# The buffer of the row maxima's parts widened from 24 to 128 columns

### Which function is being tuned?

```python
scores = jnp.einsum('bhqd,bhkd->bhqk', q, k) * scale
attn = jax.nn.softmax(scores, axis=-1)
o = jnp.einsum('bhqk,bhkd->bhqd', attn, v)
o = o.transpose(0, 2, 1, 3).reshape(b, s, D) @ Wo[i] + bo[i]
```

### Which lines change?

The buffer `mparts` has 128 columns instead of 24 for each half of a sequence. The 104 columns that GpSimd never writes are set to zero once, and the turning takes all 128 columns as its weights and writes all 128 rows of the bank. ScalarE still copies the first 24 rows. It is done in both places where such maxima are turned.

```diff
-    nmax, mparts, mT = sb("nmax", [P, 2, 2, H]), sb("mparts", [P, 2, 2, 3 * H], BF16), sb("mT", [P, 2, S], BF16)
+    nmax, mparts, mT = sb("nmax", [P, 2, 2, H]), sb("mparts", [P, 2, 2, P], BF16), sb("mT", [P, 2, S], BF16)
...
         pool.memset(r.share[:, :], 1.0 / S)
+        pool.memset(mparts[:, :, :, 3 * H:], 0.0)
...
-                ins = pe.transpose(bank[0:3 * H, qt * P:(qt + 1) * P], mparts[:, b, qt, :], m.identb[:, :])
+                ins = pe.transpose(bank[:, qt * P:(qt + 1) * P], mparts[:, b, qt, :], m.identb[:, :])
...
-    m.mparts = sb("mparts", [P, 2, 2, 3 * H], BF16)
+    m.mparts = sb("mparts", [P, 2, 2, P], BF16)
...
-                    ins = pe.transpose(bank[0:3 * H, qt * P:(qt + 1) * P], m.mparts[:, b, qt, :], m.identb[:, :])
+                    ins = pe.transpose(bank[:, qt * P:(qt + 1) * P], m.mparts[:, b, qt, :], m.identb[:, :])
...
         def _(pool):
+            pool.memset(m.mparts[:, :, :, 3 * H:], 0.0)
             pool.wait_ge(sem["i_ids_ready"], 1)
```

### Where does the old version spend its time?

The page is one execution under the profiler, slowest core; times in us unless marked ns, Lnnn a source line. Parts: engine busy times, 40 slices in busy tenths (PEclk is TensorE's granted clock), DMA queues, the critical chain, the costliest instruction groups (busy, mean ns, idle before and its releaser), DMA issues. The chain is left out here.

```text
span 1115.5 us, 21061 instructions
## 1 busy us (share of the span) xinstructions
PE 980.4 (88%) x7350; PEld 707.9 (63%) x7350; DVE 606.8 (54%) x1802; ACT 593.6 (53%) x1332; POOL 425.6 (38%) x620
## 2 busy tenths in 40 slices
PE   2499999999999998635896999996899999997898
PEld 1256666666666665323685667775688888885564
DVE  4366766666667664126354111116277777784773
ACT  4166676676666665316534543325455555543476
POOL 6326777776667666548003000014400000037200
PEclk9689999999999999866698899998799999996899
DMA  4755444645564440010100011010000010006841
GB/s 131 166 106 131 94 93 100 149 111 108 108 143 94 93 96 9 1 33 0 46 3 9 20 30 38 19 34 1 20 11 11 11 54 15 1 1 146 205 96 37
DMA packets 54416, 71.82 MB, mean 64 GB/s; under 512 B 9476, under 2 KB 46624, under 8 KB 50464
## 3 DMA queue, kind: packets, MB, share of 16 engines
q1 hardware_dynamic: 53160, 67.33, 26.0%
q0 software_dynamic: 1152, 3.15, 1.2%
HBM read 48.96 MB, written 17.56 MB: 60 GB/s over the span
## 5 line engine op out<-in xcount | busy, mean ns | idle before, releaser
L2231 DVE TENSOR_REDUCE t_nmax<-banks 128x2 f32<-128x512 f32 x256 | 166.6, 685 | 90.9 <-PE banks L2041 83.7
L2160 ACT ACTIVATE t_probs<-banks 128x512 f32<-128x512 f32 x256 | 144.9, 592 | 80.1 <-PE banks L2063 79.0
L2041 PE MATMUL banks<-t_packed 96*128 96x256 bf16 x512 | 91.3, 279 | 15.3 <-DMA t_packed<-t_qk_pairs 12.8
L2319 POOL TENSOR_SCALAR xhat<-t_rbuf,mv,rstd 128x128 f32<-128x128 f32 x128 | 100.1, 795 | 3.4
L2063 PE MATMUL banks<-t_packed 120*128 120x256 bf16 x512 | 92.6, 278 | 9.1 <-DMA t_packed<-t_mT 8.6
L2041 PEld LDWEIGHTS banks<-t_packed 96*128 96x128 bf16 x512 | 46.7, 99 | 57.7 <-issue 27.2
L858 ACT ACTIVATE hid<-banks,b 128x512 f32<-128x512 f32 x64 | 43.5, 686 | 69.0 <-PE banks L763 68.3
L2063 PEld LDWEIGHTS banks<-t_packed 120*128 120x128 bf16 x512 | 46.4, 99 | 48.2 <-issue 21.2
L1192 ACT ACTIVATE l_probs<-banks,l_shift 128x256 f32<-128x256 f32 x128 | 59.4, 472 | 28.2 <-DVE l_shift L1233 25.5
L2076 PE MATMUL banks<-t_probs,t_v 128*32 128x256 f32 x1024 | 72.9, 389 | 0.5 <-ACT t_probs L2160 0.5
L901 DVE SCALAR_TENSOR_TENSOR acc<-banks,gates,acc 128x128 f32<-128x128 f32 (+1 forms) x72 | 20.1, 342 | 97.8 <-PE banks L783 97.8
(11 more groups left out here) (374 smaller groups left out, 2091.1 us busy)
## 6 DMA issues: line engine op xcount, KB each, us to landing
t_qk_pairs<-t_parts SPq DMA_DIRECT2D x32, 384.0 KB, 2.5
t_packed<-t_qk_pairs SPq DMA_DIRECT2D x32, 384.0 KB, 5.3
t_packed<-t_qk_pairs SPq DMA_DIRECT2D x32, 256.0 KB, 5.9
t_packed<-t_qk_pairs SPq DMA_DIRECT2D x32, 128.0 KB, 6.7
w<-in_L_ffn_w SPq DMA_DIRECT2D x16, 256.0 KB, 2.7
t_packed<-t_mT SPq DMA_DIRECT2D x32, 96.0 KB
g_qk_pairs<-g_parts SPq DMA_DIRECT2D x8, 384.0 KB, 5.1
g_packed<-g_qk_pairs SPq DMA_DIRECT2D x8, 384.0 KB, 5.0
```

Source lines behind the costliest of these rows:

```text
L2041: ins = pe.matmul(m.mbank[:, n % 3, i * S:(i + 1) * S], m.packed[0:MROW, 0, p, h, c + qt * P:c + (qt + 1) * P], m.packed[0:MROW, 1, p, h, ...
L2160: act.activation(m.probs[:, n % 6, :], m.sbank[:, n % 2, :], ACT.Exp).then_inc(sem["probs_ready"], 1)
L2231: dve.tensor_reduce(m.nmax[:, b, u // 4, 2 * hp:2 * hp + 2], m.mbank[:, n % 3, :].rearrange("p (i k) -> p i k", i=2), AX.X, ALU.max, negat ...
L2319: ins = pool.tensor_scalar(m.xhat[:, k, i, :], m.rbuf[:, k, i, :], m.mv[:, k, i, 0:1], m.rstd[:, k, i:i + 1], ALU.subtract, ALU.mult)
```

### How long did it take before?

| | before |
|---|---|
| time, median of 3 runs | 1120.76 us (1116.46 to 1120.85) |
| span of the profiled execution | 1115.5 us |
| PE busy | 980.4 us (88%) |
| PEld busy | 707.9 us (63%) |
| DVE busy | 606.8 us (54%) |
| ACT busy | 593.6 us (53%) |
| POOL busy | 425.6 us (38%) |
| mean granted TensorE clock | 0.925 |

### What was expected?

TensorE was taken to bound the middle of the token layers; 2.9 + 0.7 - 0.7 us, not all on the path, gave about 2.5 us less: 1118.3 us, range 1114.0 to 1122.0.

### Faster or slower?

New time over old: 0.9969, so close to no change.

| | before | after |
|---|---|---|
| time, median of 20 runs each, same chip | 1118.11 us | 1115.07 us |
| ratio of the times | | 0.9969, 95% interval 0.9958 to 0.9981 |
| span of the profiled execution | 1115.5 us | 1110.2 us |
| PE busy | 980.4 us | 973.0 us |

The kernel is faster by about 3.5 us (0.0031 of 1118.11; by the interval 2.1 to 4.7 us). The two profiled executions lie 5.3 us apart; single executions of one kernel are spread over 6 to 9 us, so the size of the gain is read from the ratio, and its place from the profiles.

The account below looks back on a forecast made before the run.

Parts of the forecast that it names:

- TensorE sets the pace in the middle of the token layers: From 130 to 160 us TensorE is busy all 30.00 us, other engines 20.99 to 21.73; time leaving it leaves the kernel.
- The gap in front of the turnings goes away: Ahead of each narrow pair, 0.09 us vanishes: 2.9 us in the token layers, at most 0.7 in the last attention.
- Nothing is lost on the way out: After the narrow pair the next product starts 0.21 us later, 0.105 us per turning, so no loss there.
- Not all is on the path: At the stage's ends and in the last attention, only part of the time leaving TensorE leaves the kernel; about 2.5 us.
- Longer loads of weights cost at most 0.7 us: At the turnings, loads of 128 bf16 columns take 99 ns against 90, costing at most 0.7 us if not hidden.
- The zeroing on GpSimd is hidden: Added zeroing stands ahead of GpSimd's first wait; GpSimd is busy only 20.85 of the first 40 us.
- The slower outcome: Gap stays, loads cost 0.7 us, upset order some 4 us more: 1125.5 us; slower by over 0.5% had chance 0.07.

### Why was the prediction right, and where it was not?

**The cause.** The main cause of the gain of 0.31% is that TensorE no longer stands still around the turnings of the maxima, its transposes of the row maxima's parts. With 24 columns of weights it lost about 0.09 us in front of each pair and again about 0.09 us behind it; with 128 columns both are gone. With the wide buffer kept and only the turning made narrow again, the ratio to the kernel before was 1.0005 and both gaps were back. From the first to the last turning of the token layers, kernels with 24 or 64 columns took 392.0 to 392.4 us, and those with 72 or 128 took 388.3 to 389.9 us, as long as no step was moved. What decides is the number of columns of weights, with a step between 64 and 72: at 64 the gaps were whole (0.32 us from two score products to the turnings, 0.24 us from there to the next product), at 72 they were gone (0.23 and 0.12 us), although the loads of 72 columns are the longest of the four widths, 114 ns each.

The Trainium skill, "TensorEngine Tiling (Array Packing)", sections Available Configurations and Key Properties, lists 128x32 and 128x64 as modes of their own beside 128x128 and says that a change of mode, not of the tile alone, drains the engine. By that rule, the traces agree: 24 and 64 columns cost about 0.09 us each way, 72 and 128 nothing. That the lost time is the engine's emptying is the reading of the Trainium skill; the runs show the width at which it comes and goes.

A place in the last attention of the kernel before shows it from another side. Its PE timeline, start and busy time:

```profile
1065.66 0.38 PE L1530 MATMUL banks<-g_packed 96*128 96x256 bf16 x2
1065.98 0.23 PE L1538 MATMUL banks<-identb,g_mparts 128*24 128x128 bf16 x1
1065.99 0.42 PE L1568 MATMUL banks<-g_probs,g_v 128*32 128x256 f32 x3
1066.04 0.22 PE L1538 MATMUL banks<-identb,g_mparts 128*24 128x128 bf16 x1
1066.09 0.59 PE L1568 MATMUL banks<-g_probs,g_v 128*32 128x256 f32 x5
1066.62 0.39 PE L1530 MATMUL banks<-g_packed 96*128 96x256 bf16 x2
```

And the changed kernel at the same step:

```profile
1061.26 0.38 PE L1531 MATMUL banks<-g_packed 96*128 96x256 bf16 x2
1061.48 0.28 PE L1539 MATMUL banks<-identb,g_mparts 128*128 128x128 bf16 x2
1061.68 0.64 PE L1569 MATMUL banks<-g_probs,g_v 128*32 128x256 f32 x8
1062.25 0.39 PE L1531 MATMUL banks<-g_packed 96*128 96x256 bf16 x2
```

Here the narrow turnings stood beside the product of the probabilities with the values, which has 32 columns of weights. The two ran into each other with no gap between them, and the whole took 0.96 us from one score product to the next; wide, it takes 0.99 us, because the gap now lies between the turnings and the narrow product. This one pair gained nothing.

**Point by point.**

- TensorE sets the pace in the middle of the token layers, and time that leaves it there leaves the kernel: right in the main. From 130 to 160 us it is busy for 30.00 of 30.00 us in both kernels. The lead of the changed kernel, the time by which its turnings start earlier, grows from 0.5 to 4.2 us over these layers: 3.7 us of the 5.4 us that were freed there.
- The gap in front of the turnings goes away, 0.09 us per pair: right; from four wide turnings to the maxima's, 0.53 us became 0.44 us.
- Nothing is lost on the way out: wrong, and this is the step that failed. The 0.21 us from the pair's start to the next product were read as two turnings of 0.105 us. The pair's own busy time said otherwise: 0.28 us for two turnings of 0.22 us each puts the second 0.06 us behind the first, so that about 0.09 us of the 0.21 were standing still. With 128 columns the 0.21 us became 0.12 us in the token layers; at the place near the end from which the 0.21 us had been read it stayed at 0.20 us, and the loads behind had 0.4 us of idle time put down to ScalarE's exponential. Summed over the token layers from 60 us on, the intervals from the product ahead to the turnings shrank by 2.3 us and those from the turnings to the product behind by 3.1 us: 5.4 us freed, where 2.9 were forecast.
- Not all is on the path: right, but not at the places named, the ends of the stage and the last attention: the loss that the traces show lies in the middle of the token layers. Behind every second pair of turnings stand four score products and then the second product of the feed-forward network, which waits for ScalarE's last piece of the hidden layer. Arriving 0.2 us earlier, TensorE met that wait, and 0.11 us were given back, 14 times, 1.6 us in all: the idle time ahead of that product's weight loads rose from 2.4 to 4.0 us. That leaves 3.8 of the 5.4 us, and the lead grew by 3.7. With two more score products between, moved forward from a later place, the idle time was 2.4 us again. That kernel was still no faster, at a ratio to the kernel before of 0.9987 against 0.9971 for the changed kernel beside it: further on TensorE waited 0.18 us longer in seven places, 1.3 us in all, and elsewhere too.
- Longer loads of weights cost at most 0.7 us: they cost nothing that the trace shows. 99 ns instead of 90 are hidden, and the turnings follow one another at 0.06 us as before.
- The zeroing on GpSimd is hidden: right.
- The slower outcome, a gap that belongs to the kind of operands and stays: did not come about.

The forecast of 2.5 us less and the measured 3.5 us thus agree better than their terms do, and that is luck: twice the gaps were removed, and close to a third of the token layers' share was handed to a wait. The forecast time of 1118.3 us was counted from 1120.76 us, the median of 3 runs; over 20 runs the kernel before has a median of 1118.11 us. That lies inside the forecast's range of 1114.0 to 1122.0 us, as does the measured 1115.07 us, so the range alone could not have told a gain from none.

What stays open is the share of the last attention. By one pair of profiles the lead grew by 1.5 us between its first and last turnings. But that stretch took 56.4 to 57.4 us in the three profiles with narrow turnings and 54.9 to 56.5 us in the four with wide ones, so the two groups touch. No run changed one of the two places alone.

### What carries over to other kernels?

A small product with up to 64 columns of weights between wide ones costs TensorE more than its own time, here about 0.09 us on each side; padding the weights past 64 columns with zeros (72 were enough) removes it, and the turnings themselves took no longer. Or put narrow steps next to one another: at the one place where two kinds stood together, no time was lost between them. And before a gain in front of a bottleneck engine is added up, look for the next wait behind it whose slack is smaller than the gain.

### What did the runs show of the hardware?

- The width decides in a step: 64 columns behave like 24, 72 like 128.
- A load of weights is not the longer the more columns it has: in bf16 and with 128 rows, 24 columns took 90 ns, 64 took 107, 72 took 114, and 128 took 99. The Trainium skill, "TensorE: Matmul & The Clock Gate", section "Weight-path perf modes — Fast Weight Load (FWL) and DoubleRow", says that a faster way of loading is on when there are 128 columns that are not FP32. By that rule, the traces agree as far as 128 columns load more quickly than 72.
- Two narrow steps of different kinds (24 and 32 columns) started 0.01 us apart, where a narrow step behind a wide one came 0.09 us late.

The same gap stands ahead of the other narrow products, those of the probabilities with the values, 32 columns of weights in fp32, and this change leaves it there. Two places of the changed kernel's PE timeline:

```profile
152.73 0.38 PE L2064 MATMUL banks<-t_packed 120*128 120x256 bf16 x2
152.95 0.60 PE L2089 MATMUL banks<-ident,t_osb 128*128 128x128 f32 x4
...
154.71 0.38 PE L2042 MATMUL banks<-t_packed 96*128 96x256 bf16 x2
155.02 0.64 PE L2077 MATMUL banks<-t_probs,t_v 128*32 128x256 f32 x8
```

Two score products take 0.22 us until fp32 turnings of 128 columns and 0.31 us until the fp32 products of 32 columns. So the gap does not come with the type fp32.
